# Routed down-projection of a mixture of experts: six products of 88 rows replaced by five of up to 128 rows

## The diff under test

The 176 rows are split 128 + 48. The hidden tile is kept 256 columns wide: rows 0 to 175, zeros, the last 48 once more at column 192, zeros. The second transpose then puts these 48 rows on partitions 0 to 47 and again on 64 to 111. The low part of the upper half is taken in place, so one operand holds the high part on partitions 0 to 63 and the low part on 64 to 127, and one product does high and low against the weights' high part, which are stored twice as well. VectorE's product and low part become two operations each, Silu covers 240 columns, and w2 is loaded and split on 128 partitions.

```diff
+HB = H - P
+HD = P + 64
-        hid = [ring_f[:, 1024 + b * H:1024 + (b + 1) * H] for b in range(2)]
-        yb = [ring_f[:, 1376 + b * D:1376 + (b + 1) * D] for b in range(2)]
+        hid = [ring_f[:, 1024 + b * 2 * P:1024 + (b + 1) * 2 * P] for b in range(2)]
+        up = [stage[1][:, 512 + b * H:512 + (b + 1) * H] for b in range(2)]
+        yb = [ring_f[:, 1536 + b * D:1536 + (b + 1) * D] for b in range(2)]
...
-                low(e, HC, slice(W13, WE)).then_inc(s_wlo, 1)
+                low(e, P, slice(W13, WE)).then_inc(s_wlo, 1)
...
-                    act.activation(hT[b][0][0:HC, :], p_hT[b][0:HC, 0:2 * P], ACT.Copy).then_inc(s_hhi, 1)
+                    act.activation(hT[b][0], p_hT[b][:, 0:2 * P], ACT.Copy).then_inc(s_hhi, 1)
...
-                    act.activation(hid[b], p_h[b][:, H:2 * H], ACT.Copy).then_inc(s_a, 1)
+                    act.activation(up[b], p_h[b][:, H:2 * H], ACT.Copy).then_inc(s_a, 1)
...
-                    act.activation(hid[c % 2], hid[c % 2], ACT.Silu).then_inc(s_s, 1)
+                    act.activation(hid[c % 2][:, 0:HD + HB], hid[c % 2][:, 0:HD + HB], ACT.Silu).then_inc(s_s, 1)
...
-                    dve.tensor_tensor(hT[b][1][0:HC, :], p_hT[b][0:HC, 0:2 * P], hT[b][0][0:HC, :].bitcast(f32),
-                                      ALU.subtract).then_inc(s_hlo, 1)
+                    dve.tensor_tensor(hT[b][1][:, 0:P], p_hT[b][:, 0:P], hT[b][0][:, 0:P].bitcast(f32), ALU.subtract)
+                    rest = hT[b][0][64:P, P:2 * P]
+                    dve.tensor_tensor(rest, p_hT[b][64:P, P:2 * P], rest.bitcast(f32), ALU.subtract).then_inc(s_hlo, 1)
...
-                    dve.tensor_tensor(hid[b], p_h[b][:, 0:H], hid[b], ALU.mult).then_inc(s_m, 1)
+                    dve.tensor_tensor(hid[b][:, HD:HD + HB], p_h[b][:, P:H], up[b][:, P:H], ALU.mult)
+                    dve.tensor_tensor(hid[b][:, 0:H], p_h[b][:, 0:H], up[b], ALU.mult).then_inc(s_m, 1)
...
+                for b in range(2):
+                    dve.memset(hid[b][:, H:HD], 0.0)
+                    dve.memset(hid[b][:, HD + HB:2 * P], 0.0)
                 dve.tensor_copy(tokidx[:, :], p_tok).then_inc(s_rt, 1)
...
-                    mm3(p_y[b][:, 0:D], [(hT[b][0][0:HC, q * P:(q + 1) * P], hT[b][1][0:HC, q * P:(q + 1) * P],
-                                          w(HC, 0, W13 + q * D, D), w(HC, 1, W13 + q * D, D)) for q in range(2)]
-                        ).then_inc(s_y, 1)
+                    hi, lo = hT[b]
+                    for q, (a, v) in enumerate([(hi[:, 0:P], w(P, 0, W13, D)),
+                                                (lo[:, 0:P], w(P, 0, W13, D)),
+                                                (hi[:, 0:P], w(P, 1, W13, D)),
+                                                (hi[:, P:2 * P], w(P, 0, W13 + D, D)),
+                                                (hi[0:HB, P:2 * P], w(HB, 1, W13 + D, D))]):
+                        last = pe.matmul(p_y[b][:, 0:D], a, v, start=(q == 0), stop=(q == 4))
+                    last.then_inc(s_y, 1)
...
-                    for q in range(2):
-                        last = pe.transpose(p_hT[b][0:HC, q * P:(q + 1) * P], hid[b][:, q * HC:(q + 1) * HC], ident)
-                    last.then_inc(s_ht, 1)
+                    pe.transpose(p_hT[b][:, 0:P], hid[b][:, 0:P], ident)
+                    pe.transpose(p_hT[b][:, P:2 * P], hid[b][:, P:2 * P], ident
+                                 ).then_inc(s_ht, 1)
...
-    w2r = np.ascontiguousarray(a["L0_ffn_w2_routed"].reshape(NE, 2, HC, D).transpose(0, 2, 1, 3)).reshape(NE, HC, W2C)
+    w2r = np.zeros((NE, P, 2, D), np.float32)
+    w2r[:, :, 0] = a["L0_ffn_w2_routed"][:, 0:P]
+    w2r[:, 0:HB, 1] = w2r[:, 64:64 + HB, 1] = a["L0_ffn_w2_routed"][:, P:H]
+    w2r = w2r.reshape(NE, P, W2C)
```

More of the change, by code:

```diff
@@ L290, in load_experts @@
                 sp.dma_start(raw_routed[g][:, :, 1, 0:W13], w13r_d[e].rearrange("e p c -> p e c")).then_inc(s_we[g], 16)
-                sp.dma_start(raw_routed[g][0:HC, :, 1, W13:WE], w2r_d[e].rearrange("e p c -> p e c")
+                sp.dma_start(raw_routed[g][:, :, 1, W13:WE], w2r_d[e].rearrange("e p c -> p e c")
                              ).then_inc(s_we[g], 16)
@@ L296, in load_late @@
                 sp.dma_start(lo[:, 0:W13], w13r_d[e]).then_inc(s_wf[e - MAMBA_E], 16)
-                sp.dma_start(lo[0:HC, W13:WE], w2r_d[e]).then_inc(s_wf[e - MAMBA_E], 16)
+                sp.dma_start(lo[:, W13:WE], w2r_d[e]).then_inc(s_wf[e - MAMBA_E], 16)
             def xn_out(f, t):
@@ L431, in high_expert @@
                 act.activation(w_routed[:, e, 0, 0:W13], raw[:, 0:W13], ACT.Copy)
-                act.activation(w_routed[0:HC, e, 0, W13:WE], raw[0:HC, W13:WE], ACT.Copy).then_inc(s_whi, 1)
+                act.activation(w_routed[:, e, 0, W13:WE], raw[:, W13:WE], ACT.Copy).then_inc(s_whi, 1)
             def deviation(n, tt):
```

## The program it belongs to

```python
x = x + 0.5 * ffn(layernorm(x))      # 16 experts, top 4, H = 176, and one shared expert
x = x + scan_layer(layernorm(x))
x = x + 0.5 * ffn(layernorm(x))

def ffn(x):
    scores = sigmoid(gate_w @ x) + gate_b
    weights, indices = top_k(scores, 4);  weights /= weights.sum(-1)
    shared = silu(x @ w1_shared) * (x @ w3_shared) @ w2_shared
    h = silu((x @ w1[e]) * (x @ w3[e]))          # per expert e, 256 -> 176
    routed = sum_e weights_e * (h @ w2[e])       # 176 -> 256
    return shared + routed
```

## Where the time went without the edit

| | before |
|---|---|
| median of 3 | 777.72 us (775.59 to 778.63) |
| profiled execution | 780.08 us, span 778.2 us |
| PE busy | 515.4 us (66%) |
| PE weight loads busy | 493.4 us (63%) |
| DVE busy | 484.9 us (62%) |
| ACT busy | 341.1 us (44%) |
| POOL busy | 341.5 us (44%) |

### One profiled run, no edit

The page is one execution under the profiler, slowest core; times in us unless marked ns, Lnnn a source line. Parts: engine busy times, 40 slices in busy tenths (PEclk is TensorE's granted clock), DMA queues, the critical chain, the costliest instruction groups (busy, mean ns, idle before and its releaser), DMA issues. The chain is left out here.

```text
span 778.2 us, 14468 instructions
## 1 busy us (share of the span) xinstructions
PE 515.4 (66%) x3538; PEld 493.4 (63%) x3539; DVE 484.9 (62%) x1341; ACT 341.1 (44%) x981; POOL 341.5 (44%) x359
## 2 busy tenths in 40 slices
PE   4725879999999912355654937699999999800000
PEld 3714769999999911344553917599999999800000
DVE  5389947777777725276776579667777777512243
ACT  3566435555555521245463526355555555400000
POOL 2379254444444257464300401344444444067574
PEclk9956689999999965566798956799999999955555
DMA  7940043344344323222100410034334434334343
GB/s 250 290 134 20 10 128 121 123 126 124 121 124 122 98 74 99 78 88 76 54 1 0 162 31 29 27 104 125 124 123 124 124 121 120 83 97 126 94 134 95
DMA packets 51435, 79.88 MB, mean 103 GB/s; under 512 B 8469, under 2 KB 37397, under 8 KB 51405
## 3 DMA queue, kind: packets, MB, share of 16 engines
q0 software_dynamic: 13824, 37.77, 17.4%
q1 hardware_dynamic: 37581, 41.75, 16.4%
HBM read 52.22 MB, written 27.26 MB: 102 GB/s over the span
## 5 line engine op out<-in xcount | busy, mean ns | idle before, releaser
L983 PE MATMUL bank<-w_routed,ring_r 88*128 (+2 forms) x2016 | 334.7, 316 | 23.8 <-issue 13.1
L983 PEld LDWEIGHTS bank<-w_routed,ring_r 88*128 88x128 f32 (+1 forms) x2016 | 300.6, 195 | 27.6 <-issue 16.3
L375 POOL DMA_INDIRECT ring_f<-xn_scratch,tokidx x160 | 152.0, 950 | 177.8 <-PE bank L1005 172.0
L385 POOL DMA_INDIRECT w_routed<-ys_scratch,si x128 | 123.2, 963 | 97.4 <-DMA ys_scratch<-ring_f 36.9
L829 DVE SCALAR_TENSOR_TENSOR xres<-w_routed,wk,xres 128x256 f32<-128x256 f32 (+1 forms) x128 | 55.4, 493 | 83.9 <-DMA w_routed<-ys_scratch,si 63.1
L688 DVE TENSOR_TENSOR ring_f<-bank,ring_f 128x176 f32<-128x176 f32 x160 | 54.6, 341 | 55.2 <-ACT ring_f L459 38.0
L680 DVE TENSOR_TENSOR ring_r<-bank,ring_r 88x256 fp32r<-88x256 f32 x160 | 67.3, 421 | 33.2 <-ACT ring_r L451 27.5
L459 ACT ACTIVATE ring_f<-bank 128x176 f32<-128x176 f32 x160 | 50.8, 317 | 79.3 <-PE bank L983 75.5
L983 PE MATMUL bank<-w_shared,ring_r 128*128 128x368 f32 (+1 forms) x384 | 82.0, 363 | 4.5 <-DVE ring_r L703 3.7
L465 ACT ACTIVATE ring_f<-ring_f 128x176 f32<-128x176 f32 x160 | 56.1, 351 | 65.2 <-DVE ring_f L688 64.4
L698 DVE COPY ring_f<-bank 128x256 f32<-128x256 f32 x160 | 67.9, 424 | 13.9 <-DMA ys_scratch<-ring_f 4.0
(11 more groups left out here) (120 smaller groups left out, 513.4 us busy)
## 6 DMA issues: line engine op xcount, KB each, us to landing
ys_scratch<-ring_f SPq DMA_DIRECT2D x160, 128.0 KB, 1.7
raw_routed<-in_w13r SPq DMA_DIRECT2D x6, 704.0 KB
xn_scratch<-ring_f SPq DMA_DIRECT2D x32, 128.0 KB, 2.6
raw_routed<-in_w13r SPq DMA_DIRECT2D x8, 352.0 KB
ring_f<-xn_scratch,tokidx POOLq DMA_INDIRECT x160
raw_routed<-in_w2r SPq DMA_DIRECT2D x6, 352.0 KB
xres<-in_x_in SPq DMA_DIRECT2D x4, 512.0 KB, 7.6
w_routed<-ys_scratch,si POOLq DMA_INDIRECT x128
```

The source lines that it names most:

```text
L375: pool.indirect_dma_start(xg[j % UN], None, xn_dram, bass.IndirectOffsetOnAxis(ap=tokidx[:, j:j + 1], axis=0)).then_inc(s_g[j % UN], 16)
L385: pool.indirect_dma_start(cg[t % 4][:, q, :], None, ys_dram, bass.IndirectOffsetOnAxis(ap=si[:, n:n + 1], axis=0)).then_inc(s_cg[t % 4], 16)
L983: last = pe.matmul(out, a, b, start=(q == 0), stop=(q == len(terms) - 1))
```

## Timing with the edit

Run time went up by 4.1%.

| | before | after |
|---|---|---|
| median of 10 | 778.28 us (775.59 to 781.6) | 810.24 us (808.35 to 811.47) |
| ratio to before, 95% interval | | 1.0406 (1.0386 to 1.0426) |
| span of the profiled execution | 778.2 us | 809.3 us |
| PE busy | 515.4 us (66%) | 553.8 us (68%) |
| PE weight loads busy | 493.4 us (63%) | 488.6 us (60%) |

A forecast was written before the change was run, and what follows sets the result against it. TensorE was taken to pace the routed stages: about 155 steps at 0.13 us save 20 us, less 1.8 us for memsets and something for bubbles, so 777.7 becomes 761 us, range 756 to 773.

The forecast's parts named there:

- the other five stay as they are: TensorE's down-products in the routed stages: one of six dropped, the remaining five keep 0.13 us each despite 128 rows.
- The saving itself: TensorE's step in the routed stages: one down-product less saves 0.13 us, from 2.14 to 2.01 us.
- The second candidate: Loop through VectorE and ScalarE in the routed stages: grows from 1.68 to 1.96 us, just under TensorE's 2.01.
- The elementwise product of 48 columns: Added VectorE operation in the loop of the routed stages: lengthens it by about 0.13 us.
- The split of the hidden tile's low part into two VectorE operations: Link of the VectorE and ScalarE loop: adds 0.08 us, with consecutive operations overlapping by 0.08 us.
- The way to the other side: Added VectorE operations do not overlap, waits come on top: loop 2.2 us instead of 2.14, 789 us over 160 steps.
- the 6% given to slower: Whole kernel: chance 0.06 that the change makes it slower by over 0.5%.
- VectorE's memsets: Ahead of each routed stage, 8 in all at no more than 0.22 us each: below 1.8 us.

## Afterwards

### Why the prediction was wrong

**The main cause.** The change was forecast at 761 us and took 810.24. The kernel is paced by TensorE in two routed stages of 80 tiles each, and the change puts one product of 48 rows between products and transposes of 128 rows. TensorE's weight loads then stand idle 0.135 us before the 48-row load and 0.128 us after it, in every tile. With the overlap of neighbouring loads that is lost there, this costs about 0.33 us a tile, and the product that is saved gives back 0.13. The step grew from 2.13 to 2.33 us, and 0.20 us 160 times is the 32 us. With the same product taken over 128 rows, the kernel took 785.49 us, where the kernel before took 781.24 beside it. In the kernel before, with only its last product cut from 88 to 64 rows, the same two gaps appeared and it took 827.42 us against 781.24; cut to 72 rows it stayed at 0.9986 of before. So the cost comes with a product of 48 or 64 rows among products of 88 or 128, and not with one of 72; counts between 64 and 72 were not run. What happens inside TensorE was not measured; the gaps were.

The Trainium skill, "TensorEngine Tiling (Array Packing)", section Key Properties, says that changing the tiling mode drains the TensorE; its Available Configurations have 64-row tiles as the first below the full 128. The runs fit both: there is a price at 64 rows and none at 72, and it is paid at the entry and at the exit (0.135 and 0.128 us with 48 rows, 0.137 and 0.132 us with 64). That a product of 64 rows or fewer is a change of mode is an inference; no trace here names the mode.

**The step that failed** was the sentence that a contraction of 128 rows streams the same 256 columns as one of 88, "so the other five stay as they are". That holds for the products of 128 rows: with all five at 128 they took 0.65 us, 0.13 each. It passed over the product that shrinks, to 48, whose extra price stood in the sum at nothing. By the recorded starts the five took 1.04 us instead of 0.65. Some 0.05 us of that comes back, as the first of the next transposes takes 0.05 us instead of 0.11. That leaves about 0.33 us a tile against a saving of 0.13; the steps say the same, 2.33 us with the gaps and 1.99 without. The 64-row product in the kernel before cost 0.29 us a tile.

**The saving itself was sized well.** The forecast was 0.13 us a tile and a step of 2.01 us; with the 48-row product widened to 128 rows and the low part of hidden taken in one VectorE operation, the step was 1.99 us and the kernel took 757.62 us against 781.24. That kernel sums the last 48 rows wrongly; with the whole sum and the same two costs removed another took 759.24 us, its step 1.99 us too.

**The second candidate was named rightly and priced too low.** The loop through VectorE and ScalarE, 1.68 us before, was forecast at 1.96 us, just under TensorE's; it measured 2.16 us. The elementwise product of 48 columns that VectorE gained came near its forecast (0.11 us against 0.13). The split of the hidden tile's low part into two VectorE operations did not: it was forecast at 0.08 us, as if both operations overlapped their neighbours, and cost 0.29 (0.63 us from its start to the next operation's, where it had been 0.34). The second operation, on partitions 64 to 127, was held: it started only when the first had ended (0.30 us apart), and the next, back on partition 0, only when the second had (0.33 us). Started from partition 0 and otherwise unchanged, they lay 0.21 and 0.20 us apart, which makes the split 0.07 us, and the loop took 1.92 us: without the hold the forecast of the loop was good to 0.04 us. In the kernel as changed this cost nothing, since TensorE's step with its gaps lay above it: with the low part in one operation and the 48 rows kept, it took 811.88 us. It is what would have been left: with the gaps gone and the hold kept, the step was 2.16 us and the time 785.49 us, 0.6% above before; with the hold gone too it was 759.24 us, 2.7% below. The Trainium skill, "VectorE: DVE Perf Modes", section Two Vector instructions with no wait between them, has the rule for it: an instruction whose input or output starts in another group of 32 partitions than the last one of that memory waits for all earlier ones. The trace agrees, for the operation on partition 64 (0.30 us) and for the one behind it (0.33 us).

**The way to the other side** that the prediction gave, a VectorE loop of 2.2 us for 789 us, had the loop nearly right (2.16 us), and its price too: the kernel in which that loop did set the pace took 785.49 us. But it was not the cause of the 810 us, so the 6% given to slower stood for another mechanism than the one that acted. VectorE's memsets, allowed 1.8 us in all, took 72 ns each, eight times: 0.6 us.

### What to carry to other kernels

When a contraction is cut unevenly, look at the smallest piece first: a product of 48 or 64 rows between larger ones cost 0.29 to 0.33 us here, more than twice what a saved product gave, and the same product over all 128 rows took 0.13 us like its neighbours. On VectorE, an operation on the upper half of the partitions held itself and its successor, 0.22 us in all here; choose the layout so that it starts where its neighbours do. And when the forecast saving is a tenth of a microsecond a step, the other loops need the same precision: the overlap of two operations that start on the same partition can't be carried over to one that starts elsewhere.

### What the runs showed of the hardware that was not expected

PE's own busy row hid a stall: it showed 100 of 100 us before (2.13 us a step) and after (2.33 us), because the ends of matmuls are modelled. The weight loads' row told it, 100 against 88.8 us. Idle time before a group of weight loads, with nothing named that ended it, is the sign to look for.
